# GpSimd takes the low part of the value panel, and the work at the seam of time mix and channel mix is reordered, in a fused decoder layer

## The edit

Five parts: (1) the value panel's low part is subtracted by GpSimd, with a semaphore of its own; (2) VectorE weights the last chunk's first pair before the reciprocals of chunk PRE, and does three residuals and their statistics before the last scans; GpSimd's numerators and gating follow that order; (3) TensorE does both context products and the first half's transposes before the last halves of the output tiles 3 and 4; (4) the zeroing of `kb` starts earlier, ScalarE alone copies both context blocks (VectorE copied one), and there are two groups of statistics instead of three; (5) one clamp of the softmax moves from step 13 to step 14.

```diff
-WKV_PRE, WKV_OWN = 8, 13
+WKV_PRE, WKV_OWN, WKV_WEIGHTED = 8, 13, 6
-    CM_GROUPS = [(0, 3), (3, 4), (4, 5)]
+    CM_GROUPS = [(0, 3), (3, 5)]
@@ GpSimd
             for c in range(2):
+                if c:
+                    pool.wait_ge(hi_done, place_in_order[V] + 1)
+                    g.tensor_tensor(w_lo[V][:, :, :], raw[raw_at[("w", V)] % RAW][:, :, :], w_hi[V][:, :, :].bitcast(F32),
+                                    ALU.subtract).then_inc(v_low_done, 1)
                 tl = slice(TILES[c][0], TILES[c][-1] + 1)
                 pool.wait_ge(var_done, c + 1)
                 g.tensor_tensor(sc[:, 2, tl], sc[:, 4, tl], half[:, 0:KT], ALU.pow).then_inc(pow_done, 1)
...
+            tm_numerators(PRE, 0)
+            tm_numerators(PRE, 1)
+            tm_gated(PRE, 0)
+            tm_gated(PRE, 1)
+            tm_numerators(last, 0)
+            tm_gated(last, 0)
-            pool.wait_ge(wkv, wkv_before(CHUNKS - 1, 1) + WKV_OWN)
+            pool.wait_ge(wkv, wkv_before(last, 1) + WKV_WEIGHTED)
             g.memset(kb[:, :, :, :], 0.0).then_inc(kv_zeroed, 1)
...
-            for a, b in CM_GROUPS:
-                cm_token_scales(a, b)
+            cm_token_scales(*CM_GROUPS[0])
+            tm_numerators(last, 1)
+            tm_gated(last, 1)
+            cm_token_scales(*CM_GROUPS[1])
@@ ScalarE
             cm_normalise(0)
+            take_kv(0)
+
+            act.wait_ge(wkv, wkv_before(CHUNKS - 1, 1) + WKV_OWN)
+            act.wait_ge(num_done, 2 * (CHUNKS - PRE))
             cm_transposed(0)
-            cm_normalise(1)
-            cm_normalise(2)
             for n in range(KT, 2 * KT):
                 cm_part(0, n)
-            take_kv(0, [1])
             for n in range(KT, 2 * KT):
                 cm_high(0, n)
+            cm_normalise(1)
             cm_transposed(1)
@@ VectorE
             weight_low(K)
             tm_mix(0, range(KT))
             tm_lows(0, 0)
-            weight_low(V)
             tm_mix(0, range(KT, SPLITS[0]))
...
-            tm_reciprocals(c, 0)
-
-            c = PRE + 1
-            tm_recurrence(c, 0)
-            tm_reciprocals(c - 1, 1)
-            tm_recurrence(c, 1)
-            tm_reciprocals(c, 0)
-            tm_reciprocals(c, 1)
-            (then residuals and statistics of all five tiles, by CM_GROUPS)
+            c = PRE + 1
+            tm_weighted(c, 0)
+            tm_reciprocals(c - 1, 0)
+            tm_reciprocals(c - 1, 1)
+            tm_scans(c, 0)
+            tm_reciprocals(c, 0)
+            tm_residual(0)
+            tm_residual(1)
+            tm_weighted(c, 1)
+            tm_residual(2)
+            stat.settle()
+            cm_statistics(*CM_GROUPS[0])
+            tm_scans(c, 1)
+            tm_reciprocals(c, 1)
+
+            dve.wait_ge(num_done, 2 * (CHUNKS - PRE))
             dve.wait_ge(cm_halo_T_done, 1)
...
-            for dest, src in context_blocks(0, 0, ctx_banks[0][0], kb, vb):
-                v.tensor_copy(dest, src).then_inc(kv_done, 1)
...
             cm_mixed(0, 0)
+            tm_residual(3)
+            tm_residual(4)
+            cm_stat.settle()
+            cm_statistics(*CM_GROUPS[1])
+            cm_mixed(0, 1)
             weight_low(REC)
-            cm_mixed(0, 1)
@@ TensorE
                 if g == 0:
-                    pe.wait_ge(lo_done, V + 1)
+                    pe.wait_ge(v_low_done, 1)
...
             for j in range(3):
                 tm_output(j, range(KT))
-            for ks in (range(2), range(2, KT)):
-                for j in range(3, OUTS):
-                    tm_output(j, ks)
+            for j in range(3, OUTS):
+                tm_output(j, range(2))
             pe.wait_ge(res_done, 3)
             context(0, 0)
-            pe.wait_ge(wkv, wkv_before(CHUNKS - 1, 1) + WKV_OWN)
+            context(0, 1)
             (halo transposes)
+            pe.wait_ge(wkv, wkv_before(CHUNKS - 1, 1) + WKV_WEIGHTED)
             cm_transposes(0)
-            context(0, 1)
+            for j in range(3, OUTS):
+                tm_output(j, range(2, KT))
             pe.wait_ge(cm_shift_done, 1)
             cm_first_keys(0, 0)
@@ softmax, VectorE
-                if u - 1 in FFQ_STEPS:
-                    quantise_clamp(FFQ_EARLY + FFQ_STEPS.index(u - 1))
+                if u in CLAMP_STEPS:
+                    quantise_clamp(FFQ_EARLY + CLAMP_STEPS.index(u))
+CLAMP_STEPS = [u + 1 for u in FFQ_STEPS]
+CLAMP_STEPS[-2] = UNITS - 2
```

More of the change, by code:

```diff
@@ L284, in build_program @@
     place_in_order = {n: i for i, n in enumerate(split_order)}
+    low_place = {n: i for i, n in enumerate(n for n in split_order if n != V)}
     ff_source = [(w, n) for w in ("w_gate", "w_up") for n in range(NI)] + [("w_down", n) for n in range(NI)]
@@ L334, in build_program @@
     stored = sem("stored")
+    v_low_done = sem("v_low_done")
     hi_done, lo_done = sem("hi_done"), sem("lo_done")
@@ L500, in load_raw @@
                     k0, n0 = stream[i - RAW]
-                    if k0 == "w":
-                        sp.wait_ge(lo_done, place_in_order[n0] + 1)
+                    if k0 == "w" and n0 == V:
+                        sp.wait_ge(v_low_done, 1)
+                    elif k0 == "w":
+                        sp.wait_ge(lo_done, low_place[n0] + 1)
                     elif k0 == "m":
@@ L621, in _ @@
             for c in range(CHUNKS):
-                nxt, then, own = c + 1, c + 2, c >= PRE
+                then = c + 2
                 if then < CHUNKS:
@@ L626, in _ @@
                         tm_layernorm(then)
[L627 to L634, removed]
-            pool.wait_ge(wkv, wkv_before(CHUNKS - 1, 1) + WKV_OWN)
+            last = CHUNKS - 1
+            tm_numerators(PRE, 0)
[5 more added lines that the diff above has]
+            pool.wait_ge(wkv, wkv_before(last, 1) + WKV_WEIGHTED)
             g.memset(kb[:, :, :, :], 0.0).then_inc(kv_zeroed, 1)
@@ L898, in cm_transposed, with take_kv @@
                         cm_high(half_, n - 2)
-            def take_kv(part, bs):
+            def take_kv(part):
                 act.wait_ge(kv_zeroed, part + 1)
-                for b in bs:
+                for b in range(2):
                     act.wait_ge(ctx_done, 2 * part + b + 1)
@@ L990, in _ @@
             take_q(1)
-            take_kv(1, range(2))
+            take_kv(1)
             for u in range(STEPS + 1):
@@ L1223, in tm_scans @@
                 valued = steps.k
-                assert valued == wkv_before(c, h) + 6
+                assert valued == wkv_before(c, h) + WKV_WEIGHTED
                 for sums_, src in ((1, e), (0, values)):
@@ L1307, in _, with cm_statistics @@
             tm_scans(c, 1)
-            tm_reciprocals(c, 0)
-            c = PRE + 1
-            tm_recurrence(c, 0)
-            tm_reciprocals(c - 1, 1)
-            tm_recurrence(c, 1)
-            tm_reciprocals(c, 0)
-            tm_reciprocals(c, 1)
[L1318 to L1322, removed]
+            def cm_statistics(a, b):
                 dve.wait_ge(res_done, b)
@@ L1328, in _ @@
                     cm_stat.mark(v.bn_aggr(cm_mv[:, j, :], st[:, j, :]))
+            c = PRE + 1
+            cm_stat = Chain(dve, cm_stats)
+            tm_weighted(c, 0)
[12 more added lines that the diff above has]
+            dve.wait_ge(num_done, 2 * (CHUNKS - PRE))
             dve.wait_ge(cm_halo_T_done, 1)
@@ L1333, in _ @@
             dve.wait_ge(cm_shift_done, 1)
-            dve.wait_ge(kv_zeroed, 1)
-            dve.wait_ge(ctx_done, 1)
-            for dest, src in context_blocks(0, 0, ctx_banks[0][0], kb, vb):
-                v.tensor_copy(dest, src).then_inc(kv_done, 1)
             def cm_low(half_, n):
@@ L1693, in tm_values @@
                 if g == 0:
-                    pe.wait_ge(lo_done, V + 1)
+                    pe.wait_ge(v_low_done, 1)
                 if m % 2 == 0 and g >= 2:
                     pc, ph = (c, 0) if m else (c - 1, 1)
-                    pe.wait_ge(wkv, wkv_before(pc, ph) + (6 if pc >= PRE else WKV_PRE - 1))
+                    pe.wait_ge(wkv, wkv_before(pc, ph) + (WKV_WEIGHTED if pc >= PRE else WKV_PRE - 1))
                 tm_project(c, m, 1, pV[:, m % 2, :], v_done)
@@ L1769, in context @@
                 ins.then_inc(ctx_done, 1)
-            for j in range(3):
-                tm_output(j, range(KT))
-            for ks in (range(2), range(2, KT)):
-                for j in range(3, OUTS):
-                    tm_output(j, ks)
             def cm_transposes(half_):
@@ L1797, in cm_first_keys @@
             def cm_first_keys(half_, m0):
-                pe.wait_ge(lo_done, place_in_order[KEY0] + 1)
+                pe.wait_ge(lo_done, low_place[KEY0] + 1)
                 wh, wl = w_hi[KEY0 % RING], w_lo[KEY0 % RING]
@@ L1816, in cm_keys @@
             def cm_keys(n):
-                pe.wait_ge(lo_done, place_in_order[KEY[n]] + 1)
+                pe.wait_ge(lo_done, low_place[KEY[n]] + 1)
                 wh, wl = w_hi[KEY[n] % RING], w_lo[KEY[n] % RING]
```

(16 more changed lines are left out.)

## What the kernel has to compute

```python
# attention part on h = layernorm(x): time mix, then channel mix (T=2048, C=512, I=2048)
k = xk @ W_key; v = xv @ W_value; r = sigmoid(xr @ W_recept)
def step(carry, kv):                       # the wkv scan over the tokens
    a, b = carry; kt, vt = kv
    out = (a + exp(u + kt) * vt) / (b + exp(u + kt) + 1e-08)
    return (ew * a + exp(kt) * vt, ew * b + exp(kt)), out
x = x + r * wkv @ W_out
h = rmsnorm(x); sh = shift(h)
xk = h * mix_k2 + sh * (1 - mix_k2); xr = h * mix_r2 + sh * (1 - mix_r2)
k2 = square(relu(xk @ W_key2)); r2 = sigmoid(xr @ W_recept2)
x = x + r2 * (k2 @ W_value2)
# then: x + cross attention(layernorm(x), context), 16 heads, 128 keys, softmax
# then: x + FFN(layernorm(x)) with ternary weights: clip(round(w * scale), -1, 1)
```

## Baseline

| what | before |
|---|---|
| time, median of 3 runs | 423.89 us (423.45 to 424.92) |
| profiled execution, its own time | 424.02 us |
| its span, slowest core (all eight) | 422.0 us (421.0 to 422.0) |
| busy: TensorE, VectorE, ScalarE, GpSimd | 380.9, 329.6, 248.3, 86.8 us |
| mean granted clock of TensorE, by core | 0.988 to 0.992 |
| chain that ended last, by engine | TensorE 53%, VectorE 23%, ScalarE 11%, issue 8%, GpSimd 3% |

### One profiled run, no edit

The page is one execution under the profiler, slowest core; times in us unless marked ns, Lnnn a source line. Parts: engine busy times, 40 slices in busy tenths (PEclk is TensorE's granted clock), DMA queues, the critical chain, the costliest instruction groups (busy, mean ns, idle before and its releaser), DMA issues.

```text
span 422.0 us, 5365 instructions; the slowest of 8 cores (421.0 to 422.0 us)
## 1 busy us (share of the span) xinstructions
PE 380.9 (90%) x1858; PEld 286.7 (68%) x1858; DVE 329.6 (78%) x608; ACT 248.3 (59%) x481; POOL 86.8 (21%) x130
## 2 busy tenths in 40 slices
PE   0479899999997999999999999988998799999996
PEld 0347677888997647878888888767875467744542
DVE  5799899986999998997869265866769947878662
ACT  1683997877764405775556284256578744536661
POOL 1000107040102253010013000360524400313111
PEclk9999999999999999999999999999999989999999
DMA  6680637602008800206576996026524433000001
GB/s 190 209 297 3 148 126 228 240 2 99 2 1 267 281 2 2 99 2 199 157 243 195 299 358 220 2 99 199 200 96 134 150 120 99 2 0 2 25 25 50
DMA packets 26729, 53.49 MB, mean 127 GB/s; under 512 B 1232, under 2 KB 1616, under 8 KB 26704
## 3 DMA queue, kind: packets, MB, share of 16 engines
q1 hardware_dynamic: 26704, 53.18, 39.0%
HBM read 52.12 MB, written 1.05 MB: 126 GB/s over the span
## 4 chain that ended last, share of the span: by engine, by line
PE 53%; DVE 23%; ACT 11%; issue 8%; POOL 3%; DMA 1%; POOLq 0%; SPq 0%; DVEq 0%; ACTq 0%
PE ps L1864 10%; PE ps L1790 7%; PE ps L1943 4%; PE ps L1661 4%; PE ps L1994 4%; PE ps L1795 3%; PE ps L1662 3%; PE ps L1666 3%; PE ps L1983 3%; PE ps L1839 3%; DVE tm_ab L1231 2%; PE ps L1960 2%; ACT tm_hT L754 2%; ACT tm_mx L763 2%; DVE tm_x_lo L1130 2%
## 5 line engine op out<-in xcount | busy, mean ns | idle before, releaser
L1661 PE MATMUL ps<-tm_x_hi,w_hi 128*128 128x512 f32 (+2 forms) x152 | 53.4, 365 | 6.6 <-ACT tm_x_hi L776 3.5
L1662 PE MATMUL ps<-tm_x_hi,w_lo 128*128 128x512 f32 (+2 forms) x152 | 52.0, 355 | 0.0
L1661 PEld LDWEIGHTS ps<-tm_x_hi,w_hi 128*128 128x128 f32 x152 | 29.5, 194 | 12.8 <-issue 4.3
L1666 PE MATMUL ps<-tm_x_lo,w_hi 128*128 128x512 f32 (+2 forms) x152 | 35.3, 354 | 0.0
L1662 PEld LDWEIGHTS ps<-tm_x_hi,w_lo 128*128 128x128 f32 x152 | 29.6, 195 | 3.8
L1123 DVE SCALAR_TENSOR_TENSOR tm_mx<-tm_hT,rest,tm_mx 128x512 f32<-128x512 f32 (+2 forms) x44 | 26.2, 637 | 7.4 <-ACT tm_mx L763 7.4
L728 ACT ACTIVATE w_hi<-raw 128x2048 fp32r<-128x2048 f32 x10 | 19.0, 1915 | 18.8 <-DMA raw<-in_w_key 11.8
L1666 PEld LDWEIGHTS ps<-tm_x_lo,w_hi 128*128 128x128 f32 x152 | 26.0, 194 | 4.6 <-DVE tm_x_lo L1130 0.4
L1790 PE MATMUL ps<-cm_x_hi,w_hi 128*128 128x512 f32 (+1 forms) x80 | 26.8, 350 | 0.3
L971 ACT ACTIVATE xa_E<-ps,nm 128x128 f32<-128x128 f32 x64 | 22.7, 388 | 7.0 <-DVE nm L1495 7.0
L1790 PE MATMUL ps<-cm_x_hi,w_lo 128*128 128x512 f32 (+1 forms) x80 | 26.6, 347 | 0.0
(11 more groups left out here) (251 smaller groups left out, 1011.0 us busy)
## 6 DMA issues: line engine op xcount, KB each, us to landing
raw<-in_w_gate SPq DMA_DIRECT2D x7, 1024.0 KB, 6.2
raw<-in_w_down SPq DMA_DIRECT2D x5, 1024.0 KB, 7.0
raw<-in_w_key SPq DMA_DIRECT2D x4, 1024.0 KB, 7.4
raw<-in_w_up SPq DMA_DIRECT2D x4, 1024.0 KB, 6.4
raw_last<-in_w_up SPq DMA_DIRECT2D x4, 1024.0 KB, 6.2
raw<-in_w_value SPq DMA_DIRECT2D x3, 1024.0 KB, 10.5
raw_last<-in_w_down SPq DMA_DIRECT2D x3, 1024.0 KB, 6.3
tm_xi<-in_x SPq DMA_DIRECT2D x2, 1024.0 KB, 10.5
```

The source lines that it names most:

```text
L1661: mm(out[:, 0:N[c]], w_hi[i][:, k, cols], xh[k], start=k == 0, stop=False)
L1662: mm(out[:, 0:N[c]], w_lo[i][:, k, cols], xh[k], start=False, stop=False)
L1666: ins = mm(out[:, 0:N[c]], w_hi[i][:, k, cols], xl[k], start=False, stop=k == KT - 1)
```

## On the chip

Slower: a run takes 0.97% more time than it did.

| what | before | after |
|---|---|---|
| time, median of 4 runs each on one chip | 424.07 us (423.45 to 424.92) | 428.61 us (428.43 to 428.84) |
| ratio of after to before, 95% interval | | 1.0097 (1.0077 to 1.0116) |
| profiled execution, its own time and span | 424.02, 422.0 us | 428.73, 426.9 us |
| spans of the eight cores | 421.0 to 422.0 us | 423.0 to 426.9 us |
| busy: TensorE, VectorE, ScalarE, GpSimd | 380.9, 329.6, 248.3, 86.8 us | 384.0, 330.6, 249.6, 95.9 us |

The kernel became slower by 1%.

A forecast was written before the change was run, and what follows sets the result against it. TensorE, busy 380.9 of 422.0 us, was taken as the bound, so only its waits count. 423.9 + 1.6 - 2.3 - 0.6 = 422.6 us, stated as 422.5, range 419.6 to 425.0.

The forecast's parts named there:

- TensorE starts 1 to 2.5 us later: Kernel start: GpSimd's subtraction makes the value panel's low part come at 30.4 to 31.9 us; counted as +1.6 us.
- come sooner since VectorE skips its 2.29: Kernel start: the high inputs were to precede the low part, as VectorE no longer does its 2.29 us subtraction.
- Weighting the last chunk's first pair before 3.3 us of reciprocals removes TensorE's wait of 2.48 us: From the last chunk's weighting on: the reordering removes TensorE's 2.48 us wait, the most the wait itself gives.
- The 0.52 us before the output product: TensorE's wait before the output product, after the last chunk's weighting: most of its 0.52 us was to go.
- So of 3.0 us I keep 2.3: Reordered stretch around the output product: net gain of 2.3 us out of 3.0, as VectorE has no gap there.
- most of its work only changes places: VectorE through the last scans and reciprocals: it loses only 1.41 us of context copies and under 1 us of gaps.
- I count 0.6: Softmax: the last maxima no longer stand behind a clamp of some 2.3 us; counted as a gain of 0.6 us.
- The strongest way to the other side: GpSimd needs 6.2 us or more, the start costs 2.5, the reordering gives only 1.0: 425.4 us; slower had 0.19.

The follow-up runs named there:

- the new seam alone: The changed kernel with parts 1 and 5 undone (value panel's low part back on VectorE, clamp at step 13): 425.80 us against 424.62, ratio 1.0032.
- the start alone: The kernel before with one edit, GpSimd subtracting the value panel's low part: 427.56 us against 424.02, ratio 1.0077.

## Review

### Why the prediction was wrong

The forecast was 422.5 us, faster; measured were 428.61 us against 424.07, slower by 1.0%. The main cause: work was moved next to a neighbour that it cannot run beside. At the start GpSimd's subtraction of the value panel kept VectorE's first value mix waiting, 4.57 us in place of 0.74; at the seam VectorE's two-input work kept GpSimd's power waiting, 4.04 us in place of 0.71, in front of a norm that the new order had already put late. With the first undone the kernel took 426.22 us, 2.4 less; the new seam alone took 425.80 against 424.62, ratio 1.0032.

- **"TensorE starts 1 to 2.5 us later", for which +1.6 us was taken.** The sign was right. The duration, estimated at 4.7 to 6.2 us, was 4.55. The step that failed is the reason given for the order: the high inputs were to "come sooner since VectorE skips its 2.29". They came later than the low part, by the blocked mix. TensorE's wait grew from 1.1 to 2.4 us on the eight cores to 3.8 to 4.6. Undoing it gave back 2.4 us; alone on the old kernel it cost 3.5 us by the medians (ratio 1.0077, 1.0048 to 1.0107). With the subtraction of 4.55 us and no blocking TensorE could have started near 30.3 us; on the slowest core it started at 31.6. By this estimate some 1.3 of about 2.2 us of delay are the blocking, and the other 0.9 is the later low part itself (30.24 us, where TensorE had started at 29.41 before).
- **"Weighting the last chunk's first pair before 3.3 us of reciprocals removes TensorE's wait of 2.48 us."** Right: the wait is gone. The 0.52 us before the output product was said to go mostly, and stayed. What the wait gives was put too low, for the sum has no term for the clock: with the wait went a stretch at 1.2 GHz behind it (granted clock in 130 to 150 us 0.91 before, 1.00 after), and with the new seam alone TensorE stood 4.0 us sooner at the output product, and 3.8 us sooner at the last first keys.
- **"So of 3.0 us I keep 2.3."** This is the largest miss. In place of a gain of 2.3 us it measured a loss of about 1.2 (425.80 - 424.62 with the new seam alone). The prediction saw that the second group's norm would wait behind two joint residuals and statistics, and priced that at 0.7 us (3.0 - 2.3). It cost a wait of TensorE of 4.7 us, of which ScalarE spent 3.4 ready for the norm and waiting for GpSimd's stalled power; the rest is the late place of the norm. Clock is paid again: after the wait the granted clock in 170 to 200 us was 0.89 and not 1.00, and the first half's receptance took 7.2 us (178.32 to 185.48) where it had taken 5.6 (175.01 to 180.56). The clock's gain in front (some 1.5 us, 4.0 - 2.5) and its loss behind (1.6 us, 7.2 - 5.6) are about equal.
- **That "most of its work only changes places" at VectorE** was right and should have been taken further: a lead of TensorE is worth only as much as its next input is early. With VectorE made to wait for GpSimd and the norm made sooner, TensorE waited 0.6 us for the norm and then 3.3 us for VectorE's low part of the next panel. About 1.9 of these 3.3 us are VectorE's idle time that the two edits added, so the run does not show how much of the lead could be kept. In the changed kernel that low part was ready at 174.71 us, and the receptance began at 178.32.
- **"I count 0.6" for the clamp in the softmax.** No gain is seen: the changed kernel with the clamp alone put back took 428.05 us, where the whole change took 428.61, and the intervals overlap. TensorE's two waits there were 2.57 + 0.54 us before and 0.44 + 2.67 after, the same sum. The clamp went from ahead of the last maxima to ahead of a low part and the copy of probabilities behind it, for which the weighted values wait.
- **The strongest way to the other side** was named as GpSimd needing 6.2 us and the seam giving 1.0, at 425.4 us. The time ended on that side, farther out, and by another mechanism: the subtraction took 4.55 us and not 6.2, and the two engines' hold on each other was in no term.

The Trainium skill, on the page "SBUF — State Buffer", section "Who interferes with whom", says that a VectorE instruction with two inputs in SBUF and a GpSimd instruction that reads SBUF exclude each other, and that the one issued first keeps the shared pair for its whole length. By that rule the first value mix waits until the subtraction ends, and the first high input comes near 31.6 us (30.24 + 0.74 for the mix + 0.63 for the copy); the trace agrees, with 4.57 us beside 4.55 and the first matmul at 31.59. At the seam the power of 0.71 us with VectorE idle against 4.04 agrees that the two exclude each other, but not with the order: the power was held also through VectorE instructions that started after it. The Trainium skill, on the page "GPSIMD Engine Reference", section "Engine selection", puts GpSimd at about two times slower on elementwise work with two inputs; the trace agrees, 4.55 against 2.29 us for the same subtraction.

Open: how the start's cost divides between the added wait and the clock behind it (with the start alone the span of the middle core grew by 2.1 us, and that of the slowest by 3.5); whether the start's and the seam's costs add exactly (alone they are 1.0077 and 1.0032, together without the clamp 1.0083, which their intervals allow); how the seam's loss divides between the stalled power and the late norm, for VectorE's wait, which frees the power, costs time of its own; and what a kernel takes that keeps the seam's lead, since no run here kept it.

### What to carry to other kernels

Before work is moved to GpSimd, look at what VectorE does in the same microseconds: if it reads two inputs from SBUF, count on VectorE's next instruction being held for what is left of GpSimd's (4.57 us in place of 0.74 here), and on GpSimd's short steps being held in turn (4.04 in place of 0.71). When a wait is removed from the busiest engine, follow that engine to its next inputs and ask which engine makes them and when; a lead that ends in a wait can also cost clock behind it, as the wait of 4.7 us did here, and a wait that is removed can give clock back, as the one of 2.5 us did. A clamp or another bulk step in an in-order stream delays whatever stands behind it, so it gains nothing where its new neighbour is as urgent as the old: TensorE's two waits kept their sum of 3.1 us.

### What the hardware showed that was not expected

- A GpSimd step on 128 x 2 elements was held through several VectorE instructions in a row, not only through the one that ran when it began: it started at 171.25 us, and VectorE went through a mix, three low parts and a panel of 2.28 us before it ended at 175.29. The three small steps ahead of it took 0.34 to 0.65 us in place of 0.19 to 0.20.
- At the start the loss fell on the engine that started second: VectorE's mix was held, and GpSimd's subtraction took the same 4.53 to 4.55 us on all eight cores. At the seam it fell on GpSimd, though most of VectorE's instructions there started after its power, and they kept their length (2.28 us for the panel). So who starts first does not alone decide it; what else does is not shown.
- The same kernel's cores spread by 3.9 us (423.0 to 426.9) where they had spread by 1.0. Behind the same wait of 2.67 us in the softmax four matmuls of the weighted values took 1.98 us on the core of 423.0 us, and 3.78 on the core of 426.9; the mean granted clocks were 0.987 and 0.980. Some of the spread is thus the clock behind equal waits.
- Low clock moved with the waits: each seam had one stretch of it, behind the wait of 2.5 us before the change (0.91 in 130 to 150 us, all eight cores) and behind the wait of 4.7 us after it (0.89 in 170 to 200 us, seven of eight).
